# An eight-bit attention, a cross attention and an expert layer: buffers, norm tiles and an 8-bit input moved

**Profiler page.** One profiled execution on the slowest core, in us unless ns is written; L12 is line 12 of the kernel. 1 busy time (PEld: TensorE's weight loads), 2 busy tenths in 40 slices (PEclk: granted clock), 3 DMA queues, 4 the chain that ended last, 5 costly groups with the idle time before them and its releaser, 6 DMA issues.

```text
span 1409.8 us, 22313 instructions
## 1 busy us (share of the span) xinstructions
PE 1237.4 (88%) x6737; PEld 761.8 (54%) x6827; DVE 964.1 (68%) x2613; ACT 787.5 (56%) x1563; POOL 636.5 (45%) x1019
## 2 busy tenths in 40 slices
PE   8899999997776678999889999999977777789997
PEld 3344566643444456777634445665434344567775
DVE  6676544466886667888775765445568866678887
ACT  2654344335986755666535543343368776566664
POOL 3223201104887655656622242011158876565554
PEclk9999999999999998999998999999999989899999
DMA  7000000000000011111100000000000000111111
GB/s 264 1 1 1 1 1 15 1 15 0 2 2 2 1 45 46 45 46 45 48 30 1 2 1 1 1 16 1 16 1 1 2 1 1 53 38 45 50 49 38
DMA packets 18153, 32.81 MB, mean 23 GB/s; under 512 B 1726, under 2 KB 6386, under 8 KB 17906
## 3 DMA queue, kind: packets, MB, share of 16 engines
q1 hardware_dynamic: 18034, 31.38, 7.0%
HBM read 30.32 MB, written 1.05 MB: 22 GB/s over the span
## 4 chain that ended last, share of the span: by engine, by line
PE 60%; POOL 13%; DVE 11%; issue 11%; ACT 4%; POOLq 0%; DVEq 0%; ACTq 0%; another core or an unknown queue 0%
POOL shared_acf L1660 7%; PE low_banks L801 4%; PE low_banks L938 3%; PE low_banks L939 3%; PE low_banks L940 3%; PE bank L773 3%; PE low_banks L852 3%; PE bank L760 2%; PE low_banks L878 2%; PE bank L861 2%; PE low_banks L848 2%; PE low_banks L880 2%; PE low_banks L879 2%; PE bank L823 2%; POOL xn L1603 2%
## 5 line engine op out<-in xcount | busy, mean ns | idle before, releaser
L1660 POOL TENSOR_SCALAR shared_acf<-shared_acf,drin 128x512 bf16<-128x512 f32 x256 | 178.7, 698 | 47.5 <-DVE drin L1506 26.8
L1139 ACT ACTIVATE shared_acf<-shared_bd 128x512 f32<-128x512 int8 x256 | 160.1, 627 | 52.4 <-POOL shared_acf L1660 48.3
L905 PE MATMUL low_banks<-cb,shared_acf 128*128 128x128 bf16 x1024 | 105.6, 229 | 71.0 <-POOL shared_acf L1660 40.8
L905 PEld LDWEIGHTS low_banks<-cb,shared_acf 128*128 128x128 bf16 x1024 | 73.2, 102 | 135.4 <-POOL shared_acf L1660 90.0
L1695 POOL TENSOR_SCALAR hidden_r<-hid_extra 128x512 fp32r<-128x512 f32 x128 | 110.2, 863 | 70.9 <-ACT hid_extra L1151 50.7
L1695 POOL TENSOR_SCALAR hidden_r<-shared_bd 128x512 fp32r<-128x512 f32 x128 | 97.4, 762 | 92.5 <-ACT shared_bd L1151 81.3
L1530 DVE TENSOR_TENSOR hidden_r<-hid_extra,hidden_r 128x512 fp32r<-128x512 f32 x128 | 101.2, 805 | 43.1 <-POOL hidden_r L1695 43.0
L938 PE MATMUL low_banks<-hidden_r,weights_r 128*128 128x512 f32 x256 | 105.9, 414 | 27.8 <-DVE hidden_r L1530 14.4
L1422 DVE CUSTOM_DVE_ANT_0 low_banks<-low_banks,cb 128x128 f32<-128x128 f32 (+3 forms) x256 | 118.7, 518 | 15.9 <-PE low_banks L720 15.6
L1498 DVE COPY shared_bd<-low_banks 128x512 bf16<-128x512 bf16 x256 | 105.5, 415 | 28.0 <-PE low_banks L905 25.3
L1530 DVE TENSOR_TENSOR hidden_r<-shared_bd,hidden_r 128x512 fp32r<-128x512 f32 x128 | 91.5, 715 | 22.0 <-POOL hidden_r L1695 22.0
(11 more groups left out here) (267 smaller groups left out, 3236.5 us busy)
## 6 DMA issues: line engine op xcount, KB each, us to landing
w1F<-in_f_w SPq DMA_DIRECT2D x40, 256.0 KB, 2.7
w2F<-in_f_w SPq DMA_DIRECT2D x40, 256.0 KB, 2.7
X<-in_x SPq DMA_DIRECT2D x4, 256.0 KB, 3.4
wBk<-in_b_wk SPq DMA_DIRECT2D x1, 1024.0 KB, 9.8
out<-shared_acf SPq DMA_DIRECT2D x4, 256.0 KB, 3.2
cb<-in_const_b SPq DMA_DIRECT2D x1, 864.0 KB, 14.5
cf<-in_const_f SPq DMA_DIRECT2D x1, 840.0 KB, 12.3
small<-in_w_small SPq DMA_DIRECT2D x1, 709.0 KB
```

The source lines that it names most:

```text
L905: last = tr(bf_bank(2 + j % 2)[:, k * P:k * P + P], Pb[:, j % 4, k * P:k * P + P], ident_b)
L1139: av(Ed[:, j % 4, :], y8[:, j % 4, :], ACT.Exp, scale=1.0 / GRID, accum_out=dsum[:, j % 4:j % 4 + 1]).then_inc(rs["d_exp"], 1)
L1660: g.tensor_scalar(Pb[:, j % 4, :], Ed[:, j % 4, :], drin[:, j % 4:j % 4 + 1], 8.0, ALU.mult, ALU.add).then_inc(rs["d_p4"], 1)
```

**Old kernel.**

| what | before |
|---|---|
| profiled execution, its own time | 1411.54 us |
| its span in the trace | 1409.8 us |
| granted TensorE clock, mean | 0.97 |
| TensorE busy | 1237.4 us (88%) |
| VectorE busy | 964.1 us (68%) |
| ScalarE busy | 787.5 us (56%) |
| GpSimd busy | 636.5 us (45%) |
| chain that ended last, by engine | PE 60%, POOL 13%, DVE 11%, issue 11%, ACT 4% |
| GpSimd norm tiles, 128x128 f32 (L1603), 96 of them | 446 to 1507 ns, median 455 |
| VectorE subtraction, 128x512 f32 (L1530, second buffer pair) | 715 ns mean |
| ScalarE exponential, 128x512 from int8 (L1139) | 627 ns mean |

**Computes.**

```python
def _layernorm(x, axis=-1, eps=1e-05):
    m = jnp.mean(x, axis=axis, keepdims=True)
    v = jnp.var(x, axis=axis, keepdims=True)
    return (x - m) / jnp.sqrt(v + eps)
...
x = x + _L1_attn_ref(_layernorm(x, axis=-1), ...)              # stage D: 16 heads, inputs rounded to 1/16, 8 bits
x = x + _L1_xattn_ref(ctx_1024, ctx_1024, _layernorm(x, axis=-1), ...)  # stage E
x = x + _L1_ffn_ref(_layernorm(x, axis=-1), ...)               # stage F, the experts:
...
    logits = -dist2 + jnp.einsum('bld,ed->ble', x, rw) + rb
    topv, topi = jax.lax.top_k(logits, TOP_K)
    w = jax.nn.softmax(topv, axis=-1)
    hidden = jax.nn.gelu(jnp.einsum('bld,efd->blef', x, w1) + b1, approximate=False)   # 16 experts, 4 x 128 inner
    exp_out = jnp.einsum('blef,edf->bled', hidden, w2) + b2
```

**Patch.** The halves `hh` and `hl` get a fourth buffer each, and TensorE's second products run four steps behind instead of three; the evictions and sums behind them move one step later. In the experts, GpSimd computes only the scale and shift of the second sample's two norms, and VectorE writes their four tiles each, two steps later in its own loop. In the 8-bit attention GpSimd computes scale and shift with the factor of the 8-bit grid in them, and ScalarE writes the 8-bit input in four tiles straight from the stream; VectorE keeps only the cast to bf16, and GpSimd writes no norm tiles there.

```diff
@@ -131,8 +131,8 @@
     _place("F", _i, "E", 1, _p)
 for _i, _p in ((18, "T"), (18, "x2"), (19, "gate"), (20, "rank"), (22, "gate2"), (25, "gateT")):
     _place("F", _i, "F", 1, _p)
-_place("F", 108, "F", 0, "Y")
-_place("F", 135, "F", 1, "Y")
+_place("F", 109, "F", 0, "Y")
+_place("F", 136, "F", 1, "Y")
 
 VECTOR_STEPS = {"Q": 1, "K": 1, "V": 1, "P": 3, "scores": 2, "probs": 2, "out": 3, "gate": 3, "rank": 1, "gate2": 3}
 ACT_ROUNDS = sorted(set(range(0, 2 * UNITS, 3)) |
@@ -140,7 +140,8 @@
                      if i + 1 + k < 2 * UNITS})
 ACT_ROUNDS_TO = [sum(a <= i for a in ACT_ROUNDS) for i in range(2 * UNITS)]
 
-LONE, FIRST_PRODUCTS = 6, 3
+NORM_1 = (1, 15)
+LONE, FIRST_PRODUCTS, F_LAG = 6, 3, 4
 GROUPS = [(_w, 0) for _w in range(LONE)]
 for _w in range(LONE, E1):
     GROUPS += [(_w, 0), (_w - 2, 1)]
@@ -160,7 +161,7 @@
 
 
 STEPS = {"A": 4 * SLOTS * PAIRS + 19, "B": SLOTS * PAIRS + 6, "C": SLOTS * MT0 + 6, "D": 2 * UNITS + 14,
-         "E": 0, "F": SLOTS * E1 * FT1 + 9}
+         "E": 0, "F": SLOTS * E1 * FT1 + 10}
 ORDER = list(FIRST) + [p for st in STAGES for i in range(STEPS[st]) for p in PIECES[st].get(i, [])
                         if p[2] not in ("gate2", "xq", "x2", "exp", "probs", "rank")]
 NTH = {p: n for n, p in enumerate(ORDER)}
@@ -357,6 +358,7 @@
         emax = sb("emax", [P, T])
         esum = sb("esum", [P, T])
         hid_extra = sb("hid_extra", [P, 2, S])
+        halves_extra = sb("halves_extra", [P, 2, S], F32R)
         Pe = sb("Pe", [P, T, P])
         PTe = sb("PTe", [P, S])
 
@@ -467,6 +469,8 @@
         GbS = at([P, 2, S], F32)
         at = carver(hidden_r)
         hh, hl, xTh = at([P, 3, S], F32R), at([P, 3, S], F32R), at([P, SLOTS, S], F32R)
+        hh = [hh[:, k, :] for k in range(3)] + [halves_extra[:, 0, :]]
+        hl = [hl[:, k, :] for k in range(3)] + [halves_extra[:, 1, :]]
         KK = carver(weights_r3)([P, NG, S], F32R)
         QS = carver(weights_r0)([P, NG, S], F32R)
 
@@ -484,10 +488,10 @@
         per_round = """ld_w1 ld_w2 stored vec_step pool_step stats_ready xn_ready piece_full piece_free gmax_ready
             rank_step glog_ready gexp_ready gates_ready x2_ready a_hi a_s a_max a_m a_st a_exp a_sel
             a_pv a_otc e_kq e_sub e_exp e_p f_whi f_wlo f_xl f_hi f_lo f_h f_gelu f_gb f_gbc f_dn f_acc
-            f_sum""".split()
+            f_sum norm_ready""".split()
         cleared = """cstats_ready cn_ready k_ready xq_ready dq_ready pad_ready b_q b_qcs b_s b_tanh b_exp
             b_causal b_pv b_on b_ot b_otc b_out b_xadd c_g c_gub c_silu c_t c_hid c_y c_yc d_qm d_vm d_s
-            d_ya d_yv d_rin d_exp d_p4 d_pT d_ptc d_pv d_z8 d_zq""".split()
+            d_ya d_yv d_rin d_exp d_p4 d_pT d_ptc d_pv d_z8 d_zq xh_ready""".split()
         shared = {n: sem(n) for n in cleared}
         rounds = [dict(shared, **{n: sem(f"{n}_{rnd}") for n in per_round}) for rnd in range(ROUNDS)]
         vdiag = lambda t: t.rearrange("p t (h c) -> p t h c", c=P + DK)[:, :, :, 0:DK]
@@ -926,7 +930,7 @@
                     for i in range(STEPS["F"]):
                         if FIRST_PRODUCTS <= i < NF:
                             inner(i)
-                        j = i - 3
+                        j = i - F_LAG
                         if 0 <= j < NF:
                             (e, s), f, g = GROUPS[j // FT1], j % FT1, j // FT1
                             if f == 0:
@@ -935,9 +939,9 @@
                             if f == 0 and g >= 2:
                                 pe.wait_ge(rs["f_acc"], g - 1)
                             wh, wl = w2h[e % WRING][:, f * P:f * P + P], w2l[e % WRING][:, f * P:f * P + P]
-                            mm(bank[2 + g % 2][:], wh, hh[:, j % 3, :], start=(f == 0), stop=False)
-                            mm(bank[2 + g % 2][:], wh, hl[:, j % 3, :], start=False, stop=False)
-                            mm(bank[2 + g % 2][:], wl, hh[:, j % 3, :], start=False,
+                            mm(bank[2 + g % 2][:], wh, hh[j % 4], start=(f == 0), stop=False)
+                            mm(bank[2 + g % 2][:], wh, hl[j % 4], start=False, stop=False)
+                            mm(bank[2 + g % 2][:], wl, hh[j % 4], start=False,
                                stop=(f == FT1 - 1)).then_inc(rs["f_dn"], 1)
                         j = i - 7
                         if 0 <= j < NF and j % FT1 == 0:
@@ -981,6 +985,14 @@
                             act.wait_ge(rs["glog_ready"], 2 * (stage == "F") + s + 1)
                             E = E0 if stage == "C" else E1
                             av(gexp[:, :, 0:E], gsub[:, :, 0:E], ACT.Exp).then_inc(rs["gexp_ready"], 1)
+                        elif name == "xq":
+                            act.wait_ge(rs["xn_ready"], ln_no("D", s) + 1)
+                            if s:
+                                act.wait_ge(rs["dq_ready"], 3)
+                            for t in range(T):
+                                last = av(xh[:, t * P:t * P + P], X[:, s, t, :], ACT.Identity, bias=nmr[:, s, t:t + 1],
+                                          scale=rstd[:, s, t:t + 1])
+                            last.then_inc(rs["xh_ready"], 1)
                         elif name == "x2":
                             act.wait_ge(rs["xn_ready"], ln_no("F", s) + 1)
                             if s:
@@ -1275,10 +1287,9 @@
                             dve.wait_ge(free, n + 1)
                             stats(s, range(T), True)
                         elif name == "xq":
-                            dve.wait_ge(rs["xn_ready"], ln_no("D", s) + 1)
+                            dve.wait_ge(rs["xh_ready"], s + 1)
                             if s:
                                 dve.wait_ge(full, NTH["D", 0, "T"] + 1)
-                            chain(v.tensor_scalar(xh[:], xn[:, s].rearrange("p t d -> p (t d)"), GRID, None, ALU.mult))
                             v.tensor_copy(xq[:], xh[:]).then_inc(rs["xq_ready"], 1)
                             dve.wait_ge(rs["xq_ready"], s + 1)
                         elif stage == "D" and name in "QKV":
@@ -1525,13 +1536,19 @@
                         j = i - 1
                         if 0 <= j < SLOTS * E1 * FT1:
                             dve.wait_ge(rs["f_hi"], j + 1)
-                            if j >= 3:
-                                dve.wait_ge(rs["f_dn"], j - 2)
-                            v.tensor_tensor(hl[:, j % 3, :], hid1[j % 4], hh[:, j % 3, :], ALU.subtract) \
+                            if j >= 4:
+                                dve.wait_ge(rs["f_dn"], j - 3)
+                            v.tensor_tensor(hl[j % 4], hid1[j % 4], hh[j % 4], ALU.subtract) \
                                 .then_inc(rs["f_lo"], 1)
+                        if i - 2 in NORM_1:
+                            dve.wait_ge(rs["norm_ready"], NORM_1.index(i - 2) + 1)
+                            for t in range(T):
+                                last = v.tensor_scalar(xn[:, 1, t, :], X[:, 1, t, :], rstd[:, 1, t:t + 1],
+                                                       nmr[:, 1, t:t + 1], ALU.mult, ALU.add)
+                            last.then_inc(rs["xn_ready"], 1)
                         for e, k in SPLIT_AT.get(i, []):
                             split_weight(e, k)
-                        j = i - 9
+                        j = i - F_LAG - 6
                         if 0 <= j < SLOTS * E1 * FT1 and j % FT1 == 0:
                             q = j // FT1
                             e, s = GROUPS[q][0] % E1, GROUPS[q][1]
@@ -1542,7 +1559,7 @@
                                 dve.wait_ge(rs["f_sum"], ADDS[q])
                             v.scalar_tensor_tensor(dst, bank[2 + q % 2][:], b2F[:, e:e + 1], GbS[:, q % 2, :],
                                                    ALU.add, ALU.mult).then_inc(rs["f_acc"], 1)
-                        j = i - 10
+                        j = i - F_LAG - 7
                         if 0 <= j < SLOTS * E1 * FT1 and j % FT1 == 0:
                             q = j // FT1
                             s = GROUPS[q][1]
@@ -1584,7 +1601,8 @@
                             return
                         pool.wait_ge(rs["stats_ready"], ln_no(stage, s) + 1)
                         mean, var = mv[:, s, :, 0], mv[:, s, :, 1]
-                        chain(g.tensor_scalar(ve[:, s, :], var, 1.0, EPS, ALU.mult, ALU.add))
+                        unit = GRID ** -2 if stage == "D" else 1.0
+                        chain(g.tensor_scalar(ve[:, s, :], var, unit, EPS * unit, ALU.mult, ALU.add))
                         chain(g.tensor_tensor(rstd[:, s, :], ve[:, s, :], neghalf[:], ALU.pow))
                         if stage == "B":
 
@@ -1594,7 +1612,14 @@
                             chain(g.tensor_tensor(v2[:, s, :], v2[:, s, :], neghalf[:], ALU.pow))
                             chain(g.tensor_tensor(rstd[:, s, :], rstd[:, s, :], v2[:, s, :], ALU.mult))
                         chain(g.tensor_tensor(nmr[:, s, :], mean, rstd[:, s, :], ALU.mult))
```

(29 more changed lines are left out.)

**Outcome.** Change in run time: +0.97%.

The changed kernel takes 1422.34 us (median, 1420.04 to 1425.38) against 1409.3 us for the kernel before on the same chip: a ratio of 1.0097, with a 95% interval of 1.0084 to 1.0109. It is slower by about 13 us.

What follows compares the result with a forecast made beforehand. TensorE was taken to bound the middle of the experts, with savings in early steps and 8-bit attention: norm tiles 3.5, buffer 1, clock 1, 8-bit 1.3 and 0.2 make 7 us a round, 14 in two: 1395.5 us, range 1384 to 1406.

Steps and rivals of the forecast that it cites:

- 7 us a round: Whole kernel: the forecast's summed saving of 7 us a round, 14 us in two rounds, giving 1395.5 us.
- the fourth buffer: Expert stage: a fourth buffer lets TensorE ride over ScalarE's short absences, 1 us a round.
- The reading of the middle of the experts: Middle of the expert stage: TensorE alone sets the time, busy 99.92 of 100 us; buffers and longer lag save nothing.
- The way to a slower kernel that the prediction named: VectorE's and ScalarE's added work delays low halves and exponentials, net 2 us a round; 1414 us; chance of slower 0.07.
- the gaps would shrink: Early expert steps: with smaller TensorE gaps the stretch at the lower clock may shrink too, 1 us as a mean.
- 6.6 us of GpSimd's tiles: Early expert steps: GpSimd's second-sample norm tiles, 1.41 + 1.42 and 1.95 + 1.84 us, leave the chain.
- 2 us back for VectorE's: Early expert steps: VectorE's writing of two norms' tiles adds 2 us back to the chain.
- 3.5 us a round: Early expert steps: saving counted for moving norm tiles to VectorE, part of the rest being hidden behind GELU and scale.
- the 1 us estimated: Experts' norms on VectorE: one norm's four tiles take 1 us, estimated from 715 ns for a 128x512 subtraction.
- 1.5 us a round: 8-bit attention: about 1.3 us saved for the first sample, 0.2 on average for the second.
- ScalarE's cost: 8-bit attention: ScalarE gains about 1 us of work for each sample; it is busy 23.00 of 25 us.
- a low busy share: Early expert steps: VectorE has room for the norm tiles, being busy 18.66 of 30 us.

**Why the prediction was wrong.**

The prediction counted 7 us a round saved and forecast 1395.5 us; the kernel lost 13 us. The step that failed is the longer lag, TensorE's second products running four steps behind instead of three: the prediction counted 1 us a round for the fourth buffer and put the lag of four that came with it at nothing. The lag, with the evictions (VectorE's reads of the finished accumulators) that moved along with it, is the whole loss. With the lag of three put back, evictions included, and the buffers, norm tiles and 8-bit input left as changed, the kernel took 1402.4 us, a ratio of 0.9967 to the kernel before the change instead of 1.0097.

The reading of the middle of the experts was right as far as it went: TensorE bounds that stretch, and nothing was saved there. It was not left alone either: from step 44 to step 100 of the first round it took 81.32 us instead of 80.08 us. The way to a slower kernel that the prediction named, added work that delays low halves, was not the cause: TensorE's waits for low halves fell from 14.4 to 5.5 us.

**The main cause.** The lag put the second products and their evictions one step later against pieces that stayed at fixed steps, the small transposes, scores and gates of the second sample. With those pieces put one step later on every engine, and the lag, the late evictions and VectorE's tiles left as they are, the kernel took 1400.0 us (ratio 0.9946): that brings back the whole loss and more. On TensorE it works through the order of its program. With products four steps behind, three matmuls (0.69 us at 0.23 us each) fewer stand ahead of each piece, and where TensorE comes to a piece before its input is there, it stands, with work behind it that could run. TensorE in the changed kernel shows it (start us, us, then the idle time before the instruction):

```profile
527.21 0.39 PE L944 MATMUL low_banks<-hidden_r,weights_r 128*128 128x512 f32 x1
532.31 1.11 PE L620 MATMUL bank<-cf,xn 128*128 128x128 f32 x4 [4.71 <-DVE xn L1546]
...
533.64 0.63 PE L883 MATMUL low_banks<-xTl,weights_r 128*128 128x512 f32 x1
534.07 0.63 PE L884 MATMUL low_banks<-hidden_r,weights_r 128*128 128x512 f32 x1
534.50 0.63 PE L942 MATMUL low_banks<-halves_extra,weights_r 128*128 128x512 f32 x1
```

VectorE's low half for the product at 534.50 us was written from 528.11 to 529.19 us:

```profile
528.11 1.08 DVE L1541 TENSOR_TENSOR halves_extra<-hid_extra,halves_extra 128x512 fp32r<-128x512 f32 x1 [3.71 <-POOL halves_extra L1718]
```

So that product was ready 3.1 us before the transpose started, and had to stand behind it. In the kernel before, it stood ahead of the transpose, which then waited 2.67 us. The Trainium skill, page "PSUM — Partial Sum Buffer", section "Engine vs sequencer instructions", says that matmuls start and complete in program order; the trace agrees, by these 3.1 us.

The fewer matmuls alone don't make up these waits. This one grew by 2.0 us. Counted from the first inner product of the same step (526.07 us, before the change 525.30 us), TensorE came to the transpose 0.7 us sooner, and its tiles came 1.3 us later. At the transpose of the probabilities TensorE waited 4.2 us where it had waited 0.45 us, but most of that had stood elsewhere. In the kernel before, TensorE waited for an eviction just ahead of that transpose:

```profile
511.29 0.47 PE L938 MATMUL low_banks<-hidden_r,weights_r 128*128 128x512 f32 x1 [3.48 <-DVE shared_acf L1543]
...
512.91 1.11 PE L665 MATMUL bank<-cf,Pe 128*128 128x128 f32 x4 [0.45 <-DVE Pe L1314]
```

From the first inner product of that step to that of the next, both kernels take 6.7 us. So that TensorE's order of products and pieces makes most of the loss is argued here, not shown; moving the pieces also moved them against the evictions on VectorE and GpSimd.

**What made it worse: evictions moved along.** The change put VectorE's evictions one step later too, and TensorE's waits for them stayed long (13.4 us, 12.6 us before). With the lag of four but evictions at their old step the waits were 0.3 us and the kernel took 1406.1 us, as fast as the kernel before it (1406.3 us beside it), though its waits at pieces were 30.2 us. Part of that is a gain that the kernel before didn't have, for the eviction then stands three steps ahead of the next product into its accumulator instead of two. Part of it is the weight split that now stands ahead of some evictions in VectorE's order: with the two swapped the kernel took 1413.9 us (ratio 1.0049), and steps 44 to 100 took 80.08 us again. Another way runs through GpSimd, whose sum waits for the eviction and stands ahead of its norm. After the change:

```profile
523.88 1.67 POOL L1724 TENSOR_TENSOR shared_acf<-shared_acf 128x512 f32<-128x512 f32 x1 [2.42 <-DVE shared_acf L1560]
525.64 0.20 POOL L1605 TENSOR_SCALAR ve<-mv 128x4 f32<-128x4 f32 x1
```

With evictions at the old step the same two stand at

```profile
519.07 1.30 POOL L1724 TENSOR_TENSOR shared_acf<-shared_acf 128x512 f32<-128x512 f32 x1 [1.28 <-DVE shared_acf L1560]
...
521.03 0.51 POOL L1605 TENSOR_SCALAR ve<-mv 128x4 f32<-128x4 f32 x1
```

After the change the statistics for this norm were ready at 522.56 us, and GpSimd began it 3.1 us later; before the change it began 0.1 us after them (522.49 and 522.61 us). This is one source of the late tiles at the 4.71 us wait.

The gains don't add: putting the evictions back, or the pieces later, each brings back 14 us or more by the ratios. TensorE's waits, summed over the whole execution, show why no one kind of them tells the time:

| kernel | for evictions, us | for low halves, us | at pieces, us | sum, us | ratio |
|---|---|---|---|---|---|
| pieces one step later | 9.3 | 5.5 | 15.4 | 30.2 | 0.9946 |
| lag of three | 13.5 | 11.5 | 9.2 | 34.2 | 0.9967 |
| evictions at their old step | 0.3 | 6.4 | 30.2 | 36.9 | 0.9994 |
| before the change | 12.6 | 14.4 | 11.5 | 38.5 | 1 |
| eviction ahead of the split | 11.0 | 5.5 | 25.4 | 41.9 | 1.0049 |
| the changed kernel | 13.4 | 5.5 | 26.1 | 45.0 | 1.0097 |
| norm tiles on GpSimd again | 13.9 | 5.0 | 27.2 | 46.1 | 1.0088 |

The sum goes with the time, but for the last two kernels, whose intervals overlap; the waits at pieces alone don't.

**The clock.** The prediction hoped that the gaps would shrink and give back 1 us a round; they grew. Over the first 44 steps the granted clock was 0.88 and 0.92 in the two rounds, against 0.93 and 0.95 before. At the lower of its two levels (1.2 and 2.4 GHz) matmuls of one step start 0.43 us apart (533.64, 534.07, 534.50 us) instead of 0.23 us. Over the experts of both rounds TensorE stood idle 6.9 us more than before the change and was busy 7.2 us more with the same work: busy 209.85 of 235.0 us and 204.56 of 227.3 us, before 205.21 of 227.0 us and 202.02 of 221.2 us. The idle time fits its waits at products and pieces, which grew by 6.5 us; the busy time is what the lower clock can account for. So waiting and slower matmuls each make about half of the 14.3 us that the experts lost. The split is rough, as some 30 matmuls of the kernel before are missing from its trace, and no run held the clock alone. The Trainium skill, page "TensorE: Matmul & The Clock Gate", part 1, has the gate pass half or all of the pulses; the two spacings, 0.43 and 0.23 us, roughly agree.

**VectorE's norm tiles.** The prediction took 6.6 us of GpSimd's tiles off the chain, put 2 us back for VectorE's, and counted 3.5 us a round. GpSimd was rid of them, but the tiles came no earlier. In the first round's cross attention they were ready 15.7 us after the experts began (492.77 + 1.72 - 478.8 us), before the change after 15.4 us (494.88 + 1.42 - 480.9 us). In the experts' own norm they came 4.2 us later than before, 53.4 us after the experts began instead of 49.3 us. In the cross attention they stand behind two low halves in VectorE's order:

```profile
490.75 1.09 DVE L1541 TENSOR_TENSOR hidden_r<-shared_bd,hidden_r 128x512 fp32r<-128x512 f32 x1 [2.34 <-POOL hidden_r L1718]
491.76 1.09 DVE L1541 TENSOR_TENSOR hidden_r<-hid_extra,hidden_r 128x512 fp32r<-128x512 f32 x1
492.77 1.72 DVE L1546 TENSOR_SCALAR xn<-X,rstd,nmr 128x128 f32<-128x128 f32 x4
```

GpSimd's scale and shift were done at 490.14 us, 2.6 us before VectorE turned to the tiles, and these took 1.72 us here, not the 1 us estimated. With the tiles given back to GpSimd under the lag of four the kernel took 1419.0 us, which its interval doesn't tell from the changed kernel.

**The fourth buffer.** It was counted as 1 us a round that lets TensorE ride over short absences, and the lag as free. The waits for low halves did shrink, by 8.9 us over both rounds, but the lag that gave most of this cost more elsewhere: with four buffers and a lag of three they were 11.5 us, 2.9 us less than before. Nothing in the prediction priced the order of products, evictions and pieces; that is the step that failed.

**The 8-bit input.** 1.5 us a round was counted. Alone it measured 1405.8 us against 1406.3 us, a ratio of 0.9992 (0.9980 to 1.0003). A gain of 3 us lies just outside that interval; a smaller one can't be excluded. ScalarE's cost was set too low: its four tiles took 0.48 us each, 1.9 us for a sample, where about 1 us was counted.

What stays open: how the loss divides exactly between the stalls at pieces, the stalls at evictions and the clock, since each mend moves all three; how much of the gain from later pieces has to do with the lag at all, since no run moved them with the lag of three; and what VectorE's tiles and the fourth buffer are worth apart, since the run with lag three, 1402.4 us, holds both.

**What to carry to other kernels.**

A longer lag in a software pipeline takes work out from in front of everything else in the engine's program. Before adding one, list the pieces placed at fixed steps of the same in-order engine, and move them by the same step. Then look at what follows the lag (evictions, sums) and keep each at the earliest step its input allows, ahead of work that nothing waits for yet.

To price work moved to a less busy engine, read where it will stand in that engine's order and what the instructions ahead of it wait for: a low busy share didn't make the tiles any earlier here.

**What the runs showed of the hardware.**

Here the stalls came with a slower clock, and the kernel lost about twice the waits: 6.5 us more of waits went with a granted clock of 0.93 and 0.96 over the experts of the two rounds, where it had been 0.97 and 0.98, and the kernel lost 13 us. After the 4.71 us in which TensorE stood, its next matmuls started 0.43 us apart; with the pieces one step later the same transpose waited 1.78 us, and the matmuls behind it started 0.23 us apart:

```profile
526.10 0.66 PE L620 MATMUL bank<-cf,xn 128*128 128x128 f32 x4 [1.78 <-DVE xn L1546]
526.52 0.48 PE L882 MATMUL bank<-hidden_r,weights_r 128*128 128x512 f32 x1
526.83 0.39 PE L883 MATMUL bank<-xTl,weights_r 128*128 128x512 f32 x1
527.06 0.40 PE L884 MATMUL bank<-hidden_r,weights_r 128*128 128x512 f32 x1
```

The length of one wait doesn't settle it: in the kernel before TensorE stood 3.48 us at the eviction, and its next matmuls started at 511.29, 511.60 and 511.82 us, 0.31 and 0.22 us apart.
